# Expert biases of the first product folded into the weights; routing, number and residual transfers reordered

**Profiler page.** How to read it: one execution, slowest core, us unless ns; L and a number is a source line. 1 busy time by engine, 2 the same in 40 slices (tenths; PEclk the granted TensorE clock), 3 DMA queues, 4 the chain that set the end, 5 groups by cost and what they waited for, 6 DMA issues and landing times.

```text
span 2281.3 us, 38399 instructions
## 1 busy us (share of the span) xinstructions
PE 2125.9 (93%) x11652; PEld 1712.1 (75%) x11652; DVE 1535.6 (67%) x4349; ACT 1441.9 (63%) x3737; POOL 1293.5 (57%) x1458
## 2 busy tenths in 40 slices
PE   7999999999999998888998999999999999798993
PEld 6677777787777776667776788787888888577882
DVE  7768686868686858456666767567676676455665
ACT  5868686868686867343444777667777676433443
POOL 4756555555555554566654646566666655356661
PEclk9999999999999999999998999999999999899996
DMA  3320000000000003333332001001010000522426
GB/s 128 131 82 29 1 29 1 28 1 29 1 29 1 20 4 123 88 95 91 100 123 72 20 10 38 29 19 47 10 38 29 1 20 13 208 76 66 160 87 244
DMA packets 55140, 132.34 MB, mean 58 GB/s; under 512 B 12256, under 2 KB 30208, under 8 KB 53920
## 3 DMA queue, kind: packets, MB, share of 16 engines
q1 hardware_dynamic: 37216, 92.58, 11.1%
q0 software_dynamic: 17728, 37.32, 6.0%
HBM read 81.51 MB, written 48.35 MB: 57 GB/s over the span
## 4 chain that ended last, share of the span: by engine, by line
PE 74%; DVE 8%; ACT 6%; issue 5%; DMA 2%; POOL 2%; another core or an unknown queue 2%; SPq 0%; ACTq 0%; DVEq 0%; POOLq 0%
PE bank L621 6%; PE bank L1431 5%; PE bank L643 5%; PE bank L1451 5%; PE bank L2141 5%; PE bank L603 4%; PE bank L1416 3%; PE bank L588 3%; PE bank L1331 2%; PE bank L2117 2%; PE bank L2115 2%; PE bank L2116 2%; PE bank L1333 2%; PE bank L589 2%; PE bank L1332 2%
## 5 line engine op out<-in xcount | busy, mean ns | idle before, releaser
L1111 POOL TENSOR_TENSOR P<-P,rc 128x128 f32<-128x128 f32 (+3 forms) x512 | 354.8, 724 | 357.5 <-DVE rc L929 357.2
L921 DVE CUSTOM_DVE_ANT_0 P<-bank,tab 128x512 f32<-128x512 f32 (+3 forms) x512 | 240.4, 485 | 116.1 <-PE bank L589 111.2
L765 ACT ACTIVATE P<-P,mn 128x128 f32<-128x128 f32 (+3 forms) x512 | 281.6, 552 | 38.8 <-DVE mn L921 33.5
L776 ACT COPY PT<-bank 128x512 f32<-128x512 f32 (+1 forms) x384 | 194.4, 516 | 98.4 <-PE bank L603 90.5
L1930 POOL TENSOR_TENSOR q<-rf,q 128x512 fp32r<-128x512 f32 x128 | 163.4, 1299 | 137.7 <-ACT q L1553 137.6
L1923 POOL TENSOR_TENSOR rf<-rp 128x512 f32<-128x512 f32 x128 | 163.5, 1278 | 134.3 <-DVE rp L1750 132.9
L2348 POOL DMA_INDIRECT yD<-Yf,place x142 | 140.3, 988 | 155.1 <-ACT Yf L2205 124.4
L603 PE MATMUL bank<-cst,P 128*128 128x128 f32 x1280 | 207.1, 276 | 15.1 <-POOL P L1111 8.0
L2191 ACT ACTIVATE sgf<-glf 128x256 f32<-128x256 f32 x142 | 59.3, 417 | 236.6 <-DVE glf L2262 186.7
L588 PE MATMUL bank<-q 128*128 128x512 f32 (+3 forms) x512 | 185.0, 372 | 10.1 <-DVE mn L921 5.0
L603 PEld LDWEIGHTS bank<-cst,P 128*128 128x128 f32 x1280 | 153.1, 141 | 43.1 <-POOL P L1111 11.0
(11 more groups left out here) (237 smaller groups left out, 5995.4 us busy)
## 6 DMA issues: line engine op xcount, KB each, us to landing
hD<-hh SPq DMA_DIRECT2D x16, 512.0 KB
W1lf<-w1lD SPq DMA_DIRECT2D x2, 4096.0 KB
yg<-yD SPq DMA_DIRECT2D x14, 512.0 KB, 4.5
X<-in_x SPq DMA_DIRECT2D x8, 512.0 KB, 4.5
stage<-in_w SPq DMA_DIRECT2D x8, 512.0 KB, 3.6
w1hD<-W1A SPq DMA_DIRECT2D x8, 512.0 KB, 2.6
w1lD<-stage SPq DMA_DIRECT2D x8, 512.0 KB, 3.6
rD<-xn SPq DMA_DIRECT2D x8, 512.0 KB
```

The costliest lines, as they stand in the source:

```text
L765: i = e.activation(ps, ps, ACT.Exp, bias=mn[:, pb, t:t + 1], scale=-1.0, accum_out=rs[:, pb, t:t + 1])
L776: e.copy(PT[:, h % 2, PTO[cs[0]]:PTO[cs[0]] + w], bank[4 + n % 2][:, 0:w]).then_inc(q.a_pt, 1)
L921: e.tensor_tensor_reduce(out=P[:, pb, OFF[t]:OFF[t] + w], in0=score(h, t), in1=tab[:, 512 - w:512], scale=-SLOPES[h % 16], scalar=3e38, op ...
L1111: i = e.tensor_tensor(ps, ps, rc[:, h % 3, t:t + 1].broadcast_to([128, w]), ALU.mult)
```

**Starting point.**

| | before |
|---|---|
| median of three runs | 2277.2 us |
| the profiled execution, own time | 2283.09 us |
| its span in the trace | 2281.3 us |
| granted TensorE clock, mean | 0.978 |
| PE busy | 2125.9 us, 93% |
| DVE busy | 1535.6 us, 67% |
| ACT busy | 1441.9 us, 63% |
| POOL busy | 1293.5 us, 57% |
| PE share of the chain that ended last | 74% |

**Reference program.**

```python
def _L0_ffn_ref(x, norm_w, gate_w, gate_b, mlp1_w, mlp1_b, mlp2_w, mlp2_b):
    # x is the layer norm of the residual
    h = x * jax.lax.rsqrt(jnp.mean(x * x, axis=-1, keepdims=True) + eps) * norm_w
    flat = h.reshape(-1, D)
    logits = flat @ gate_w.T + gate_b
    vals, idx = jax.lax.top_k(logits, K)
    wts = jax.nn.softmax(vals, axis=-1)
    t1 = jnp.einsum('td,efd->tef', flat, mlp1_w) + mlp1_b
    act = _swiglu(t1, LIMIT)
    y = jnp.einsum('tei,edi->ted', act, mlp2_w) + mlp2_b
    sel = jnp.take_along_axis(y, idx[:, :, None], axis=1)
    out = jnp.sum(sel * wts[:, :, None], axis=1).reshape(x.shape)
    return x + out
```

**Patch.** The bias of the first expert product goes into the weights. The normalized row's first column is set to one, the first column's weight row, scaled, is subtracted from the other 255, and the first row of each expert's stored weights is replaced by the bias. The same subtraction is made in the gate's weights. The bias product of every slot goes away. Around this, choices of experts are made in earlier slots between units, four groups of number transfers are issued ahead of the slots, the eight residual loads of the last stage are each tied to a slot, and one rank of attention B's last batch stands later in PE's order.

```diff
                         for t in (2 * half, 2 * half + 1):
-                            i = e.tensor_scalar(hh[:, t], X[:, bt % 3, t], mvs[:, 1, t, 0:1], r2[:, t:t + 1], ALU.subtract,
-                                                ALU.mult)
+                            i = e.tensor_scalar(hh[:, t, 1:D], X[:, bt % 3, t, 1:D], mvs[:, 1, t, 0:1], r2[:, t:t + 1],
+                                                ALU.subtract, ALU.mult)
...
                     def gate_norm():
-                        e.wait_ge(d_gw, 48)
+                        e.wait_ge(d_gw, 80)
                         e.tensor_tensor(gw[:], gw[:], nw[:].rearrange("p (k a) -> p k a", a=1).broadcast_to([128, 2, E]),
                                         ALU.mult).then_inc(v_gw, 1)
-
-                    def norm_w1(i):
-                        e.wait_ge(d_w1s, 16 * i + 16)
-                        for kc in range(2):
-                            e.tensor_scalar(stage[:, kc], stage[:, kc], nw[:, kc:kc + 1], None, ALU.mult).then_inc(v_w1, 1)
+                        e.tensor_scalar(gw0[:], gw0[:], nw0[:, 0:1], None, ALU.mult).then_inc(v_gw, 1)
+                        e.wait_ge(d_b0, 32)
+                        e.tensor_scalar(first_rows, first_rows, nw0[0:E, 0:1], None, ALU.mult).then_inc(v_gw, 1)
+                        e.wait_ge(v_gw, 2)
+                        e.tensor_tensor(gw[:], gw[:], gw0[:].rearrange("p (a k) -> p a k", a=1).broadcast_to([128, 2, E]),
+                                        ALU.subtract).then_inc(v_gw, 1)
+
+                    def norm_w1(i, kc):
+                        e.wait_ge(d_w1s, 32 * i + 32)
+                        e.scalar_tensor_tensor(stage[:, kc], stage[:, kc], nw[:, kc:kc + 1], share[:, 0:512], ALU.mult,
+                                               ALU.subtract).then_inc(v_w1, 1)
...
-                            elif at == 55:
+                            elif at == 53:
                                 top_two(e, q, 3, bt - 1, lg, v8, i8, if8, dv)
-                            elif at == 57:
+                            elif at == 54:
                                 route(e, q, 0, bt - 1, 0)
...
+                            if bt == 0 and hl:
+                                norm_w1(p, 0)
+                                norm_w1(p, 1)
...
-                        if bt == 0:
-                            norm_w1(p)
...
+                    e.wait_ge(p_qs, 4)
+                    e.dma_start(first_rows, T["w1"][0, :, 0:512]).then_inc(d_b0, 16)
...
+                    e.wait_ge(v_gw, 4)
+                    e.dma_start(w0D, first_rows).then_inc(d_b1, 16)
...
                                 e.dma_start(stage[:].rearrange("p a b -> p (a b)"), T["w1"][:, k]).then_inc(d_w1s, 16)
+                                e.dma_start(share[:, 0:512], w0D[k].partition_broadcast(128)).then_inc(d_w1s, 16)
+                                e.wait_ge(p_w1, 2 * i + 1)
+                                e.dma_start(w1hD[:, k], W1h[:, k % W1_STAY].bitcast(F32)).then_inc(d_w1o, 16)
                                 e.wait_ge(p_w1, 2 * i + 2)
-                                e.dma_start(w1hD[:, k], W1h[:, k % W1_STAY].bitcast(F32)).then_inc(d_w1o, 16)
                                 e.dma_start(w1lD[:, k], stage[:].rearrange("p a b -> p (a b)")).then_inc(d_w1o, 16)
...
+                            e.wait_ge(d_w1o, 32 * E)
+                            first = [bD[i:i + 1, 0:E * 512].rearrange("a (k n) -> a k n", k=E) for i in range(2)]
+                            e.dma_start(W1A[0:1, 0:W1_STAY, 0].bitcast(F32), first[0][:, 0:W1_STAY]).then_inc(d_w1o, 16)
+                            e.dma_start(w1hD[0:1, :, 0:512], first[0]).then_inc(d_w1o, 16)
+                            e.dma_start(w1lD[0:1, :, 0:512], first[1]).then_inc(d_w1o, 16)
...
-                        e.matmul(o[:], on[:, a:a + 1].broadcast_to([128, 128]), BR[:, 0:512], start=True, stop=False)
                         for kc in range(2):
                             wh = W1h[:, ex, kc].rearrange("p x n -> p (x n)")
                             wl = W1l[:, ex, kc].rearrange("p x n -> p (x n)")
-                            e.matmul(o[:], XTh[:, k, kc], wh, start=False, stop=False)
+                            e.matmul(o[:], XTh[:, k, kc], wh, start=kc == 0, stop=False)
...
+                    for n in range(4, 8):
+                        put_ids(e, ph, BL - 1, n)
                     for a in range(NS):
                         if a + 6 < NS:
                             gather(e, ph, q, a + 6)
-                        if a < 4:
-                            put_ids(e, ph, BL - 1, a + 4)
-                        elif 16 <= a < 28 and a % 3 != 0:
+                        if 16 <= a < 28 and a % 3 != 0:
...
+                        for bt in range(NB):
+                            if bt == NB // 2:
+                                fetch_ids(e, ph, 1)
+                            e.wait_ge(f_up, T0 + (14 + 3 * bt if bt < NB // 2 else 32 + 4 * bt))
+                            e.dma_start(xr[:, bt], rDv[1][bt]).then_inc(d_xr, 16)
```

More of the change, by code:

```diff
@@ L70, in program @@
         bD = dram("bD", [2, E * 768])
+        w0D = dram("w0D", [E, 512])
         w1hD, w1lD = dram("w1hD", [128, E, 1024]), dram("w1lD", [128, E, 1024])
@@ L88, in program @@
         gb = sb("gb", [128, E])
+        nw0, gw0 = sb("nw0", [128, 1]), sb("gw0", [128, E])
         mhalf = sb("mhalf", [128, TT])
@@ L471, in attention_a @@
                 share = hh[:].rearrange("p t d -> p (t d)")
+                first_rows = share[0:E, 512:1024]
                 def turned(bt, kc):
@@ L659, in gate_logits @@
                         if bt == 0:
-                            e.wait_ge(v_gw, 1)
+                            e.wait_ge(v_gw, 4)
                         for t in range(TT):
@@ L810, in scalar @@
                     exps(1)
-                    e.wait_ge(d_b0, 16)
+                    e.wait_ge(d_b0, 32)
                     e.copy(bh[:], stage[:, 0, 0:48]).then_inc(a_bh, 1)
@@ L878, in gate_in @@
                                 e.wait_ge(q.m_h, 2 * bt)
+                            else:
+                                e.memset(hh[:, :, 0:1], 1.0)
                         for t in (2 * half, 2 * half + 1):
-                            i = e.tensor_scalar(hh[:, t], X[:, bt % 3, t], mvs[:, 1, t, 0:1], r2[:, t:t + 1], ALU.subtract,
-                                                ALU.mult)
+                            i = e.tensor_scalar(hh[:, t, 1:D], X[:, bt % 3, t, 1:D], mvs[:, 1, t, 0:1], r2[:, t:t + 1],
+                                                ALU.subtract, ALU.mult)
                         if half:
@@ L1196, in sync @@
                             e.dma_start(gb[:], T["gate_b"].partition_broadcast(128)).then_inc(d_gw, 16)
+                            e.dma_start(nw0[:], T["norm_w"][0, 0:1].partition_broadcast(128)).then_inc(d_gw, 16)
+                            e.dma_start(gw0[:], T["gate_wT"][0, 0].partition_broadcast(128)).then_inc(d_gw, 16)
                             e.dma_start(WO[:], T["wo"][0]).then_inc(d_wo, 16)
@@ L1220, in sync @@
                         if bt == 0:
-                            e.wait_ge(d_b1, 32)
+                            e.wait_ge(d_b1, 48)
                             for i, k in enumerate(W1_ORDER):
@@ L1225, in sync @@
                                 e.dma_start(stage[:].rearrange("p a b -> p (a b)"), T["w1"][:, k]).then_inc(d_w1s, 16)
+                                e.dma_start(share[:, 0:512], w0D[k].partition_broadcast(128)).then_inc(d_w1s, 16)
+                                e.wait_ge(p_w1, 2 * i + 1)
+                                e.dma_start(w1hD[:, k], W1h[:, k % W1_STAY].bitcast(F32)).then_inc(d_w1o, 16)
                                 e.wait_ge(p_w1, 2 * i + 2)
-                                e.dma_start(w1hD[:, k], W1h[:, k % W1_STAY].bitcast(F32)).then_inc(d_w1o, 16)
                                 e.dma_start(w1lD[:, k], stage[:].rearrange("p a b -> p (a b)")).then_inc(d_w1o, 16)
+                            e.wait_ge(d_w1o, 32 * E)
[3 more added lines that the diff above has]
+                            e.dma_start(w1lD[0:1, :, 0:512], first[1]).then_inc(d_w1o, 16)
+                    e.wait_ge(d_w1o, 32 * E + 48)
                     e.wait_ge(q.m_qk, 2 * NU)
@@ L1495, in tensor @@
                             scores(u + 1, 2)
-                            if p == 6 and bt:
-                                e.wait_ge(q.v_xT, turned(min(bt + 1, NB - 1), 1))
+                            if p == 6 and bt and nx:
+                                e.wait_ge(q.v_xT, turned(bt + 1, 1))
                                 e.wait_ge(q.v_lg, bt)
[L1499 to L1502, removed]
+                                e.wait_ge(a_v, 8 * bt + 9)
                                 rank(e, 1, bt - 1)
@@ L1512, in tensor @@
                             turn_p(u, 2)
+                            if p == 6 and bt == NB - 1:
```

(19 more changed lines are left out.)

**Effect.** The kernel needs nearly the same time, 0.36% more.

The kernel after takes 2286.29 us (median of 24 runs) against 2277.89 us for the kernel before (24 runs). The ratio is 1.0036, with a 95% interval from 1.0025 to 1.0047: slower, by about 8 us. The profiled execution took 2289.27 us by itself and spans 2287.4 us in the trace. Each trace is of one execution: the one before lies 5 us above the median of its kernel, the one after 3 us, so a difference of a few us between two traces can be that of two executions.

The account below looks back on a forecast made before the run. TensorE was taken to set the pace in the expert slots. From 2277 us, 26 off in the slots, 6 lost ahead of them and 4 off for removed waits gave 2253; predicted 2252 us, between 2238 and 2268.

Parts of the forecast that it names:

- The size of a product: Expert slots: one 512-column product out of each of 142 slots, counted at 0.23 us a slot, 33 us in all.
- the allowance for waits: Expert slots: some wait for the activation's copy, a shorter group lengthens this; a fifth off 33 us leaves 26 us.
- The price ahead of the slots: Batch 0 of attention A: half to one us for each of eight experts, about 1 us longer start; 6 us lost.
- The ring of split, store and load: Batch 0 of attention A: one expert's weights take 2.41, 4.34 and 3.75 us, without slack; an added broadcast load delays it.
- The gain from the reorderings: First slots of both expert stages: sooner choosing, earlier number transfers and spread residual loads remove some waits, 4 us.
- The way to the other side: Whole kernel: late ring load costs 32 us, slots give only 15 us, about 2294 us; chance of slower 0.04.
- a ring that stops DVE: Batch 0 of attention A: the ring's load lands late, DVE stops each pair of heads 4 us more, 32 us.
- latency that leaves 15 us to the slots: Expert slots, in the way to the other side: latency binds them, so they give only 15 us.

**Why the prediction was wrong.**

I forecast 2252 us and a sure gain; measured were 2286 us, 0.36% slower than before.

**The size of a product was right.** It was put at 0.23 us a slot from the distance of two neighbours. Undisturbed slots went from 3.02 to 2.80 us, so it was 0.22 us. (The prediction's own sum gives 2253, not 2252 us.)

**The step that failed is the allowance for waits: "a shorter product group lengthens those waits; I take off a fifth, which leaves 26 us".** It read 94% busy as: TensorE's work sets the slot, and nearly all that is taken off TensorE comes off the slot. The waits were to grow by 7 us. They grew by 30 us and took the whole gain. Measured by itself, the product's removal made the kernel before 0.22% slower (0.09 to 0.35%); putting it back into the kernel after, on zeros, brought that from 1.0036 to 1.0017 of the kernel before. Both stages together took 495.3 us before and 496.4 us after. This is the main cause of the outcome.

The starts in the traces say where the waits stand. Each slot has two places at which TensorE can be late: ahead of its up products (a group that the bias product used to open) and ahead of its down product. The table sums, over both stages, the distance from the start of one TensorE instruction to the start of the next (us), by the place of the second one. In the last three rows the gathers and scatters of the slots are plain transfers issued by SyncE in place of indirect ones issued by GpSimd:

| kernel | inside the up group | ahead of the up group | ahead of the down product | all else |
|---|---|---|---|---|
| before | 199.9 | 13.3 | 66.9 | 215.1 |
| after | 171.2 | 22.2 | 88.0 | 215.1 |
| after, bias product put back on zeros | 202.0 | 10.6 | 69.3 | 212.7 |
| before, bias product left out | 171.3 | 19.4 | 86.5 | 218.8 |
| before, number read once a stage | 203.7 | 4.1 | 56.9 | 218.2 |
| after, number read once a stage | 170.1 | 4.0 | 80.2 | 220.4 |
| after, SyncE's plain transfers in the slots, product put back | 206.7 | 17.4 | 49.0 | 228.8 |
| after, SyncE's plain transfers in the slots | 173.1 | 38.5 | 52.5 | 235.7 |
| the same, number read once a stage | 173.1 | 4.0 | 37.8 | 261.9 |

The removal gave its 28.7 us inside the group (199.9 to 171.2). Of these 8.9 us went again ahead of the group and 21.1 us ahead of the down product.

**Where it went, first part: reads of the expert number, ahead of the up group.** TensorE's sequencer reads a number into a register ahead of each product group and works out the weights' addresses from it; in one slot looked at 0.75 us passed from the read to the first product. The bias product needed no such address, so it ran while the addresses were worked out; it was partly free. With it gone, TensorE waits at that place: 8.9 us in the kernel after, and 21.1 us with SyncE's transfers. With the number read once a stage the distance there is 4 us, with the product or without. The changed kernel's stages then fell by 21.7 us and the old kernel's by 12.4 us, and the changed kernel came to 0.9930 of the kernel before, while the old one with the same edit stood at 1.0013. So without the reads the change is faster; with them it is slower. (Those two differ by 18 us in the whole time and by 8.2 us in the stages; the old kernel's trace has one wait of 14 us for a late signal in attention B.) In kernels nearly free of late signals the reads cost the changed slots 23.0 us, much the same. This part is shown; in the kernel after it is the smaller one.

**Second part: late signals of TensorE, ahead of the down product.** In many of the short slots DVE starts on TensorE's result 2.4 us after the product starts in place of 0.4, because the completion signals come together, late, and the next down product then waits up to 1.4 us more. There were 33 such places in the slots after and 21 before; with the reads gone, 32 in the changed kernel and 9 in the old. The distances ahead of down products that follow such a place within 3 us sum to 25.6 us before and 43.3 us after, 17.7 of the 21.1 us. With the reads gone it is 20.6 and 38.0 us, 17.4 of 23.3. With SyncE's transfers, where there were one such place and none, the removal lengthened the distance ahead of the down product by 3.5 us alone; and without reads as well, undisturbed slots ran at 2.80 us one after another, so the way through the activation does fit into the shorter slot. With the slots' gathers and scatters issued by ACT or by SyncE as plain transfers there were none or one in 142 slots, in four kernels. So in the slots they come with GpSimd's issuing of indirect transfers; whether with the issuer or with the indirection was not separated. How TensorE's signals are held back, why the shorter slots have more of these places, and why the kernel before settled into some 30 slots of 3.02 us without one, is open.

The Trainium skill, page "Perfetto Trace Analysis", section "Summary: the profiler window per engine type", says that the end which the profile gives for a TensorE instruction is estimated and that the travel of its signal is not shown. The trace agrees: in one slot late in stage 2 of the kernel after, by the page's rows, the last up product ended at 2201.57, while the semaphore events put its signal at 2203.55; only the waiting engine's row, 2.42 us `<-remote`, gives the delay away.

**The price ahead of the slots.** I counted 6 us for batch 0 and the start. The first slot's down product did start 6.0 us later, but only 2.2 us of it arose in batch 0. The ring of split, store and load that I had feared stayed at 12.6 us a round: the broadcast load came in, and the low part's store shrank from 4.34 to 3.08 us. The rest is 1.5 us in batches 1 to 7, the net of one batch stretched by 6.0 us by late signals and six shorter ones, and 2.3 us at the change of stage.

**The gain from the reorderings.** I counted 4 us. The kernel with everything but the removal is 0.17% slower than before (0.03 to 0.32%), about 4 us, batch 0 included, where 6 - 4 = 2 us slower was counted. Undoing the sooner choice in attention A alone gave 1.0064 of the kernel before, against 1.0036 for the kernel after, on another chip and with intervals that touch, so no loss by that reordering is seen, nor a gain shown. The others were not run by themselves.

**The way to the other side.** I named a ring that stops DVE (32 us) and latency that leaves 15 us to the slots. The second half was nearer the truth, but stronger: the slots gave nothing, and what bound them was late signals and the reads, not the latency of undisturbed slots. The first did not occur. The measured time lies between the forecast and this way's 2294 us, by other terms than either.

**What to carry to other kernels.**

An engine that is 94% busy in a stage does not own the stage: before taking work off it, look at what stands ahead of each group of its instructions, the reads and address sums of its sequencer among them, and ask what the removed instruction was covering. A cheap trial, leaving the work out and ignoring the result, would have told here in one run that the removal is worth nothing. Busy time does not show where a gain goes; the distances from start to start, summed by place, do. And where a steady slot has a round, undisturbed length, a shorter one may run into limits that the old length hid.

**What the runs showed of the hardware.**

TensorE's completion signals can be held back for about 2 us in the slots while its products go on starting. Other signals arrive meanwhile: in the 1.1 us before the end of the 33 holds of the kernel after lies a signal of a transfer in all 33 and one of DVE in 11. Outside the slots it was longer: from 385.72 to 389.95 us beside four of GpSimd's indirect number transfers, and in the kernel before with the number read once a stage 14 us, from 1423.71 to 1437.72 us, right behind four more. Each batch has such transfers, most of them without a hold. In all seven kernels with GpSimd's gathers and scatters there were 9 to 33 holds in 142 slots, in the four without 0 or 1.

A read of one number from on-chip memory into a register of TensorE took 0.30 us (the middle of 284 reads of the kernel after), and 0.75 us passed until the first product that needs it. The Trainium skill, page "DMA: Bandwidth & Descriptors", section "Latency and other measured facts", gives a floor of about 600 ns for such a load; here it took half of that, and the measurement decides.
